# A graph attention kernel: the second eight gathers of a chunk wait for the first product of that chunk's own round

## The chip, the cores and the metric

The kernel runs on one core of one Trainium2 chip. The metric is the device time of one execution in microseconds (us); three executions of the kernel before gave 1527.78, 1528.84 and 1534.06 us, median 1528.84 us.

## What is computed

The reference is one layer of a graph transformer over 3125 nodes of 256 features and 50000 edges, sorted by their target node. Three branches use the normalised nodes: attention along the edges, a linear attention over all nodes, and, after a second normalisation, eight experts of which each token takes one. The change touches only the attention along the edges:

```python
q = (feats @ Wq.T + bq).reshape(bs, NHEAD, HDIM).transpose(1, 0, 2)
k = (feats @ Wk.T + bk).reshape(bs, NHEAD, HDIM).transpose(1, 0, 2)
v = (feats @ Wv.T + bv).reshape(bs, NHEAD, HDIM).transpose(1, 0, 2)
r, c = (edge_index[:, 0], edge_index[:, 1])          # source, target
sim = jnp.einsum('hed,hed->eh', q[:, c, :], k[:, r, :]) * scale
m = jax.ops.segment_max(sim, c, num_segments=bs)
p = jnp.exp(sim - m[c])
attn = p / jax.ops.segment_sum(p, c, num_segments=bs)[c]
agg = jax.ops.segment_sum((attn.T[..., None] * v[:, r, :]).transpose(1, 0, 2).reshape(-1, 256), c, num_segments=bs)
```

Each edge needs the k and v row of its source node. These rows lie in a table in device memory, so they are gathered.

## The kernel before, in words

`graph_layer` runs the stages one after the other. The one at hand is `attention` (L752). The edges are cut into 416 steps of 128 edges, and the steps into 26 chunks of 16 (`U = 16`). One gather (L845, an indirect DMA that GpSimd issues) brings the 128 rows of one step, each of 520 numbers (256 of k, then 8 times 33 of v with a one), into one sixteenth of a slot. There are two slots, `slot[0]` (called `slot` in the rows) and `slot[1]` (called `at_slot`); chunk q goes to slot q mod 2. Gathers 0 to 15 of chunks 0 and 1 are issued elsewhere (`gather_chunk`, L529); those of chunks 2 to 25 come from the loop of L836, which the change touches.

The work goes in rounds. Round n (`body`, on each engine) does two things:

- **The product phase, for chunk n.** TensorE spreads q over the edges of each step (`spread_q`, L1039). VectorE makes eight products of q and k (L981), the j-th over steps 2j and 2j+1 of the chunk, each followed by a sum over the 32 numbers of a head (L902). Between them stand the pieces of the running maximum of chunk n-1 (`chain`), on VectorE, TensorE and ScalarE.
- **The pv phase, for chunk n-1.** For each of its 16 steps VectorE multiplies v by the weights (L1015, "pv"), TensorE sums by target node (L1094), and three steps later VectorE adds the sum to `agg` (L973). The last three additions are made in the next product phase.

Round 0 has no pv phase, and after round 25 comes a last one without products. Rounds 2 to 23 are a loop of 11 turns of two rounds each (`rounds`, L804), so that each engine takes a branch back ahead of rounds 4, 6, 8 and so on to 22.

What a gather waits for: every fourth one waits for `idx_ready` (ScalarE has copied four columns of indices, L854) and for `pv_made`. Both say that chunk q-2 no longer needs this part of the slot, and both come out of the pv phase of round q-1. VectorE in turn waits ahead of product j for `arrived` of steps 2j and 2j+1 (L978):

```python
# VectorE, round n, product j (L978 to L982)
dve.wait_ge(S.arrived[par * 8 + j], 32 * turn + 32)
dve.wait_ge(S.q_spread, 8 * n + j + 1)
wait(dve, S.reduced, 8 * n + j - 1)
dve.tensor_tensor(prod[...], pq[j % 3][...], slot[par][:, 2 * j:2 * j + 2, 0:D], ALU.mult).then_inc(S.prod_made, 1)
```

`prod_made` is counted up by 8 in each round; it was waited for by TensorE (L1037) and by VectorE's own sums (L900) only.

Of the kernel before, what the change touches and what calls it, by code (L numbers as in the profile page):

```python
# [31 lines left out]
U = 16  # L32
# [496 lines left out]
def gather_chunk(pool, m, par, slot):  # L529

    for u in range(U):
        pool.indirect_dma_start(slot[:, u, :], None, m.kv_d,
                                bass.IndirectOffsetOnAxis(ap=m.src_e[:, par, u:u + 1].bitcast(U32), axis=0)).then_inc(m.sem.arrived[par * 8 + u // 2], 16)
# [218 lines left out]
def attention(nc, m):  # L752
# [5 lines left out]
    with ExitStack() as ctx:  # L758
# [35 lines left out]
        S = m.sem  # L794
# [22 lines left out]
        with nc.Block() as block:  # L817
            @block.sync
            def _(sp):
                def body(n, c, nxt, par, turn):  # L820
                    if n is not None:
                        wait(sp, S.hotT_made, n)
                        sp.dma_start(locrow[:, :], loc_c[bass.ds(n, 1), :].to_broadcast([TT, U * 128])).then_inc(S.loc_in, 16)
                rounds(sp, body)

            @block.gpsimd
            def _(pool):
                pool.memset(one[:], 1.0).then_inc(S.at_const, 1)
                pool.memset(row[:], -RESET).then_inc(S.at_const, 1)
                pool.memset(rowb[:], -RESET).then_inc(S.at_const, 1)  # L830
                pool.memset(fall2[:], 1.0).then_inc(S.at_const, 1)

                pool.iota(sign[:, 0:1], pattern=[[0, 1]], base=1, channel_multiplier=-2, allow_small_or_imprecise_dtypes=True).then_inc(S.at_const, 1)
                pool.iota(sign[:, 1:2], pattern=[[0, 1]], base=0, channel_multiplier=1, allow_small_or_imprecise_dtypes=True).then_inc(S.at_const, 1)
                gather_chunk(pool, m, 1, slot[1])
                with pool.Fori(1, CH // 2) as k:  # L836
                    for par in range(2):
                        for u in range(U):
                            if u % 4 == 0:

                                pool.wait_ge(S.idx_ready, 8 * k + 4 * par + u // 4 - 7)
                                pool.nop(nofuse=True)
                                pool.wait_ge(S.pv_made, 2 * U * k + U * par + u + 4 - 2 * U)
                                pool.nop(nofuse=True)
                            pool.indirect_dma_start(slot[par][:, u, :], None, m.kv_d,  # L845
                                                    bass.IndirectOffsetOnAxis(ap=m.idx[:, par, u:u + 1].bitcast(U32), axis=0)).then_inc(S.arrived[par * 8 + u // 2], 16)

# [851 lines left out]
```

## Time and profile before

| | |
|---|---|
| Median of three executions | 1528.84 us (1527.78 to 1534.06) |
| Span of the profiled execution | 1760.6 us; the page gives no other time of that execution |
| Busy share of that span | TensorE 59%, VectorE 56%, ScalarE 25%, GpSimd 30% |
| Granted TensorE clock, mean | 0.75 of full speed |
| Gathers of L845 | 384, together 366 us of GpSimd |
| VectorE idle ahead of the additions L973 | 282.7 us, of which 223.5 us put down to "remote" |
| Stretch of the attention rounds | 287 to 1312 us of the span |

The profiled execution took longer than the others: its span is 231.8 us over their median. A row of the timeline is an instruction (or several merged) with its start, its length, and in brackets how long its engine had been idle before it and what released it.

### The profile page before, as it was taken

The numbers are of one execution on the slowest core, as the hardware profiler recorded it, in microseconds if no ns is written. First come the engines' busy times: TensorE is split into PE (matmuls) and PEld (weight loads), VectorE is DVE, ScalarE is ACT, GpSimd is POOL, SyncE is SP. The second block draws the span as 40 slices with busy tenths as digits, with TensorE's granted clock in tenths as the row PEclk, the third lists the DMA queues.
The fourth block names the chain that finished last, engine by engine and source line by source line (L and its number), as shares of the span: only waits on it lengthen the run. The fifth ranks groups of instructions, "written<-read, shape, count | busy, mean of one in ns | idle before, by whom it ended". The sixth has DMA issues, their size and how long they took to land. (4 is left out here: it accounts for less than half of the span.)

```text
span 1760.6 us, 21501 instructions
## 1 busy us (share of the span) xinstructions
PE 1037.2 (59%) x4059; PEld 679.8 (39%) x4060; DVE 980.2 (56%) x2602; ACT 432.1 (25%) x1253; POOL 536.9 (30%) x608
## 2 busy tenths in 40 slices
PE   0489473555555555455655555555568706999950
PEld 0255342333333333333433333333345704676730
DVE  5479865766666566666666666666687400000017
ACT  1222251222222222222222222222232401212111
POOL 1234434333333343334333333434300060000024
PEclk9999666766666676767677767766669557999985
DMA  4622404333444444434433334444400024424214
GB/s 141 130 73 64 130 1 132 109 109 110 121 117 122 112 129 119 126 109 119 119 114 109 109 114 115 131 120 131 116 25 0 0 70 134 141 83 138 85 36 122
DMA packets 86497, 179.78 MB, mean 102 GB/s; under 512 B 14979, under 2 KB 51909, under 8 KB 86413
## 3 DMA queue, kind: packets, MB, share of 16 engines
q0 software_dynamic: 39872, 117.67, 24.5%
q1 hardware_dynamic: 42125, 57.30, 10.2%
q10 hardware_dynamic: 4416, 4.01, 0.7%
q14 instruction: 70, 0.57, 0.1%
q8 instruction: 14, 0.23, 0.1%
HBM read 157.65 MB, written 21.63 MB: 102 GB/s over the span
## 5 line engine op out<-in xcount | busy, mean ns | idle before, releaser
L1094 PE MATMUL at_pa<-at_pv,at_hot 128*125 128x264 f32 x832 | 326.5, 534 | 247.3 <-DVE agg L973 143.5
L973 DVE TENSOR_TENSOR agg<-agg,at_pa 125x264 f32 x416 | 177.3, 426 | 284.4 <-remote 223.5
L1094 PEld LDWEIGHTS at_pa<-at_pv,at_hot 128*125 128x125 f32 x832 | 193.8, 259 | 340.9 <-issue 282.0
L845 POOL DMA_INDIRECT at_slot<-kv_d,idx x192 | 183.0, 953 | 317.9 <-DVE at_pv L1015 192.0
L845 POOL DMA_INDIRECT slot<-kv_d,idx x192 | 182.9, 953 | 306.4 <-DVE at_pv L1015 165.7
L1039 PE MATMUL at_pq<-q,at_hotT 125*128 x1248 | 217.8, 316 | 38.8 <-DVE agg L1026 22.8
L1039 PEld LDWEIGHTS at_pq<-q,at_hotT 125*128 125x128 bf16 x1248 | 137.0, 111 | 111.8 <-issue 58.9
L1419 DVE TENSOR_TENSOR yb<-xp,b 128x256 f32<-128x256 f32 (+1 forms) x32 | 13.6, 425 | 270.6 <-PE xp L1450 270.6
L902 DVE TENSOR_REDUCE at_sc<-at_prod 128x16 f32<-128x512 f32 x208 | 139.2, 669 | 0.0
L860 ACT ACTIVATE at_habs<-iota_w,nloc_e 128x125 f32<-128x125 f32 x416 | 131.1, 386 | 0.2 <-issue 0.2
L854 ACT ACTIVATE idx<-src_e 128x4 int32 (+1 forms) x100 | 20.5, 205 | 439.1 <-DVE at_pv L1015 418.6
L1450 PE MATMUL xp<-w,hm 128*128 128x256 f32 (+1 forms) x512 | 112.5, 380 | 1.0 <-ACT hm L1404 0.8
L1475 POOL DMA_INDIRECT cb_y<-y_d,slot_i x25 | 33.0, 1318 | 257.1 <-PEq L1470 249.8
L1441 PE MATMUL xp<-hT,w 128*128 128x489 f32 x256 | 108.4, 582 | 0.7 <-ACT hT L1396 0.7
L1450 PEld LDWEIGHTS xp<-w,hm 128*128 128x128 f32 (+1 forms) x512 | 94.2, 185 | 18.0 <-ACT hm L1404 1.6
L981 DVE TENSOR_TENSOR at_prod<-at_pq,slot 128x512 f32<-128x512 f32 x104 | 71.1, 684 | 39.3 <-issue 22.2
L864 ACT ACTIVATE at_hot<-at_habs,one_col 128x500 f32<-128x500 f32 x104 | 74.0, 712 | 47.1 <-PE at_pa L1094 42.2
L1015 DVE TENSOR_TENSOR at_pv<-slot,at_pp 128x264 f32<-128x264 f32 x208 | 84.8, 423 | 0.0
L1015 DVE TENSOR_TENSOR at_pv<-at_slot,at_pp 128x264 f32<-128x264 f32 x208 | 84.8, 423 | 0.0
L1404 ACT ACTIVATE hm<-xp,b 128x489 f32<-128x489 f32 x64 | 42.9, 670 | 163.1 <-PE xp L1441 163.1
L981 DVE TENSOR_TENSOR at_prod<-at_pq,at_slot 128x512 f32<-128x512 f32 x104 | 71.0, 682 | 11.8 <-PE at_pq L1039 6.9
L1441 PEld LDWEIGHTS xp<-hT,w 128*128 128x128 f32 x256 | 49.3, 193 | 55.6 <-issue 48.8
(295 smaller groups left out, 1408.4 us busy)
## 6 DMA issues: line engine op xcount, KB each, us to landing
w<-in_w SPq DMA_DIRECT2D x16, 1024.0 KB, 7.3
at_locrow<-loc_d SPq DMA_DIRECT2D x26, 500.0 KB
slots_d<-slot SPq DMA_DIRECT2D x7, 512.0 KB
kv_d<-vst SPq DMA_DIRECT2D x25, 128.9 KB
base<-in_x SPq DMA_DIRECT2D x5, 625.0 KB
kv_d<-kst SPq DMA_DIRECT2D x25, 125.0 KB
slot<-kv_d,idx POOLq DMA_INDIRECT x192
at_slot<-kv_d,idx POOLq DMA_INDIRECT x192
```

Source lines behind the costliest of these rows:

```text
L845: pool.indirect_dma_start(slot[par][:, u, :], None, m.kv_d, bass.IndirectOffsetOnAxis(ap=m.idx[:, par, u:u + 1].bitcast(U32), axis=0)).the ...
L860: last = act.activation(habs[:, u % 4, :], m.iota_w[:, :], ACT.Abs, bias=at(m.nloc_e, c)[:, u:u + 1])
L864: act.activation(hot[:, 4 * (g % 2):4 * (g % 2) + 4, :], habs[:, :, :], ACT.Relu, bias=m.one_col[:, 0:1], scale=-1.0).then_inc(S.hot_made, 1)
L902: dve.tensor_reduce(sc[:, :, 2 * j:2 * j + 2].rearrange("p h i -> p i h"), prod[:, j % 2, :, :].rearrange("p i (h d) -> p i h d", h=H), X, ...
L973: dve.tensor_tensor(dst, dst, pa[u % 3][:, 0:H * VW].rearrange("p (h c) -> p h c", h=H), ALU.add).then_inc(S.added, 1)
L981: dve.tensor_tensor(prod[:, j % 2, :, :], pq[j % 3][:, :].rearrange("p (i d) -> p i d", i=2), slot[par][:, 2 * j:2 * j + 2, 0:D], ALU.mult ...
L1015: dve.tensor_tensor(pv[:, u % 4, :, :], slot[1 - par][:, u, D:KV].rearrange("p (h c) -> p h c", h=H), spread(ph[:, :, u], 2, VW), ALU.mult ...
L1039: mm = pe.matmul(pq[j % 3][:, (u % 2) * D:(u % 2 + 1) * D], hotT[:, u, :], at(m.q3, window)[:, part, :], start=(part == 0), stop=(part == 2))
L1094: pe.matmul(pa[u % 3][:, 0:H * VW], hot[:, u % 8, :], pv[:, u % 4, :, :].rearrange("p h c -> p (h c)"), start=True, stop=True).then_inc(S. ...
L1404: act.activation(hm[:, f, 0:CAP], p1[f % 2][:, 0:CAP], ACT.Relu, bias=at(b1, e)[:, f:f + 1]).then_inc(S.hm_made, 1)
L1441: mm = pe.matmul(p1[f % 2][:, 0:CAP], w1[par][:, c, f * 128:(f + 1) * 128], hT[par][:, c, 0:CAP], start=(c == 0), stop=(c == 1))
L1450: mm = pe.matmul(p2[i % 2][0:sizes[i], 0:D], hm[:, f, 128 * i:128 * i + sizes[i]], w2[par][:, f, :], start=(f == 0), stop=(f == FC - 1))
```

## The change

In the loop of GpSimd, ahead of gather 8 of a chunk (`u == U // 2`), a third wait is put behind the two that were there. Chunk q is 2k + par, so the value is 8q + 1: the first of the eight products of round q has been made.

```diff
@@ attention, block.gpsimd
                                 pool.wait_ge(S.pv_made, 2 * U * k + U * par + u + 4 - 2 * U)
                                 pool.nop(nofuse=True)
+                                if u == U // 2:
+
+                                    pool.wait_ge(S.prod_made, 16 * k + 8 * par + 1)
+                                    pool.nop(nofuse=True)
                             pool.indirect_dma_start(slot[par][:, u, :], None, m.kv_d,
```

GpSimd, in the loop, gathers 4 to 11 of a chunk of slot 0, before (one row of DMAs holds three like the one above it):

```order
L843 REGISTER_ALU [waits idx_ready]
L845 DMA slot<-kv_d,idx 128x520 [waits pv_made]
L845 DMA slot<-kv_d,idx 128x520 x3
L841 REGISTER_ALU
L843 REGISTER_ALU [waits idx_ready]
L845 DMA slot<-kv_d,idx 128x520 [waits pv_made]
L845 DMA slot<-kv_d,idx 128x520 x3
```

The same place with the change, where all lines from here on are four higher:

```order
L843 REGISTER_ALU [waits idx_ready]
L849 DMA slot<-kv_d,idx 128x520 [waits pv_made]
L849 DMA slot<-kv_d,idx 128x520 x3
L841 REGISTER_ALU
L843 REGISTER_ALU [waits idx_ready]
L847 ISA [waits pv_made]
L849 DMA slot<-kv_d,idx 128x520 [waits prod_made]
L849 DMA slot<-kv_d,idx 128x520 x3
```

Gather 8 has got the wait for `prod_made`, and the wait for `pv_made` stands on an empty instruction ahead of it. Nothing else is moved, on this engine or another; gathers 9 to 15 stand behind gather 8 as before.

## Rows read from the trace of the kernel before

**Rows 1.** The page: span, and busy time, share and count of each engine

```profile
span 1760.6 us, 21501 instructions
PE 1037.2 (59%) x4059; PEld 679.8 (39%) x4060; DVE 980.2 (56%) x2602; ACT 432.1 (25%) x1253; POOL 536.9 (30%) x608
```

**Rows 2.** Groups of instructions of VectorE, 287 to 1312 us: count, busy, mean ns, idle before

```profile
L973 DVE TENSOR_TENSOR agg<-agg,at_pa 125x264 f32 x400 | 170.4, 426 | 282.7 <-remote 223.5 <-issue 30.0 <-PE at_pa L1094 22.1
...
L981 DVE TENSOR_TENSOR at_prod<-at_pq,slot 128x512 f32<-128x512 f32 x104 | 71.1, 684 | 39.3 <-issue 22.2 <-PE at_pq L1039 13.0
```

**Rows 3.** Timeline of VectorE, round 11 (first and last product, first pvs), then round 12

```profile
709.83 0.68 DVE L981 TENSOR_TENSOR at_prod<-at_pq,at_slot 128x512 f32<-128x512 f32 x1
...
723.18 0.69 DVE L981 TENSOR_TENSOR at_prod<-at_pq,at_slot 128x512 f32<-128x512 f32 x1
...
727.92 1.44 DVE L1015 TENSOR_TENSOR at_pv<-slot,at_pp 128x264 f32<-128x264 f32 x4
...
739.33 0.43 DVE L973 TENSOR_TENSOR agg<-agg,at_pa 125x264 f32 x1 [2.80 <-remote]
...
747.87 0.43 DVE L973 TENSOR_TENSOR agg<-agg,at_pa 125x264 f32 x1 [7.77 <-remote]
...
752.65 0.69 DVE L981 TENSOR_TENSOR at_prod<-at_pq,slot 128x512 f32<-128x512 f32 x1 [3.00 <-PE at_pq L1039]
...
765.20 0.69 DVE L981 TENSOR_TENSOR at_prod<-at_pq,slot 128x512 f32<-128x512 f32 x1
```

**Rows 4.** Timeline of GpSimd: chunk 12's gathers 0, 1, 11, then 12 to 15

```profile
730.62 0.95 POOL L845 DMA_INDIRECT slot<-kv_d,idx  x1 [15.16 <-DVE at_pv L1015]
731.88 0.95 POOL L845 DMA_INDIRECT slot<-kv_d,idx  x1 [0.30 <-issue]
...
744.44 0.95 POOL L845 DMA_INDIRECT slot<-kv_d,idx  x1 [0.30 <-issue]
750.54 0.95 POOL L845 DMA_INDIRECT slot<-kv_d,idx  x1 [5.16 <-ACT idx L854]
...
754.31 0.95 POOL L845 DMA_INDIRECT slot<-kv_d,idx  x1 [0.30 <-issue]
```

**Rows 5.** Timeline of VectorE, round 25, where no gather is left: its pv phase

```profile
1293.19 1.44 DVE L1015 TENSOR_TENSOR at_pv<-slot,at_pp 128x264 f32<-128x264 f32 x4
...
1304.19 0.42 DVE L973 TENSOR_TENSOR agg<-agg,at_pa 125x264 f32 x1
```

**Rows 6.** Timeline of VectorE at 589 and 791 us: the first products of rounds 8 and 13

```profile
589.07 0.69 DVE L981 TENSOR_TENSOR at_prod<-at_pq,slot 128x512 f32<-128x512 f32 x1 [3.73 <-PE at_pq L1039]
...
791.33 0.42 DVE L973 TENSOR_TENSOR agg<-agg,at_pa 125x264 f32 x1
791.67 0.69 DVE L981 TENSOR_TENSOR at_prod<-at_pq,at_slot 128x512 f32<-128x512 f32 x1
```

**Rows 7.** Timeline of ScalarE at 729 us: the copy of indices ahead of chunk 12's gathers

```profile
729.50 0.20 ACT L854 ACTIVATE idx<-src_e 128x4 int32 x1 [4.12 <-DVE at_pv L1015]
```

**Rows 8.** Page, DMA issues: a GpSimd indirect DMA, us from issue to landing

```profile
slots_d<-q,rt_put POOLq DMA_INDIRECT x25, 3.7
```

**Rows 9.** Windows: stretch, its us, busy us of PE, PEld, DVE, ACT, POOL, clock, DMA share, GB/s

```profile
756.00:757.00 1.00, 1.00 (x7) 0.74 (x5) 0.90 (x3) 0.97 (x4) 0.00 (x0) 0.50 0.90 258
757.00:757.50 0.50, 0.50 (x4) 0.18 (x2) 0.50 (x2) 0.44 (x1) 0.00 (x0) 0.50 0.36 142
757.50:758.00 0.50, 0.32 (x3) 0.10 (x1) 0.47 (x4) 0.00 (x0) 0.00 (x0) 0.50 0.00 0
```

## The prediction

> **What bounds the kernel now.** I began with the page's head: a span of 1760.6 us with no engine busy over 59% of it [rows 1], so no engine is the limit throughout and the waits count. The change sits in the attention rounds (287 to 1312 us), so I read VectorE's groups there. It works almost without a break but for two groups: the additions L973 have 282.7 us of idle time ahead of them, and the first products of the rounds on slot 0 have 39.3 us [rows 2]. In the timeline of a round one sees where [rows 3]: two pauses late in the pv phase, 2.80 and 7.77 us, and 3.00 us ahead of the product that opens round 12. Nowhere does a product wait for a gather.
>
> The two pauses coincide with the train of gathers: gathers 0 to 11 of chunk 12 start from 730.62 to 744.44 [rows 4], and VectorE goes on at 747.87. It is tempting to see in them what the change is about. But the runs that count have a median of 1528.84 us, which is 231.8 us less than the span [rows 1], and whatever lies around the span only makes the gap larger. Almost the same amount, 223.5 us, is the idle time put down to "remote" [rows 2]. Outside the attention rounds I found no idle group of VectorE of unknown cause. So I read the pauses as something that belongs to the profiled execution, and the timed round as one without them. All that follows is made on that round; its differences are laid on the median, not on the span.
>
> **The timed round.** Let P be the start of the first product of a round.
> - The last product starts 13.35 us after P in round 11 and 12.55 us after P in round 12 [rows 3]; the first pv 18.1 us after P in round 11 (727.92 - 709.83) [rows 3].
> - Without pauses, the first pv to the last addition of a pv phase takes 11.00 us, as in round 25, where no gather runs (1304.19 - 1293.19) [rows 5]. The next product can start 0.34 us later, as 791.67 follows 791.33 [rows 6]. So P comes 11.34 us after the first pv.
> - Ahead of rounds 4, 6, ... 22, ten in all, VectorE takes the loop's branch and is idle for 2.7 to 3.73 us before the product [rows 3, 6]; the group row has them together, 39.3 us including smaller waits [rows 2]. The product's operand from TensorE was spread in the round before, so I put this down to the branch. Then P comes 14 us or more after the first pv.
> - Gather 0 starts 2.70 us after the first pv (730.62 - 727.92) [rows 3, 4], and gathers follow each other at 1.256 us (12 starts, 0 to 11, in 13.82 us) [rows 4]. So GpSimd would be free for gather 8 at 2.70 + 8 x 1.256 = 12.75 us after the first pv.
>
> **What the change adds, step by step.** It adds one wait and one empty instruction per chunk, 24 times. The instructions cost nothing: gathers 4 and 8 carry two such waits today and the spacing is no wider, 0.30 us of gap each [rows 4]. GpSimd's sequencer gets to them while the gather before is under way; if that cover went, a few tenths of a us per chunk would be bare.
>
> What the wait costs depends on when its product is made. A product takes 0.69 us [rows 3]. From the end of what GpSimd waits for to its gather 0.92 us pass: the copy of indices ends at 729.70 [rows 7] and the gather starts at 730.62 [rows 4]. The bounds of this wake-up are the 0.30 us of a gather that waits for nothing [rows 4] and some 1.1 us. I take 0.9, as it is the same engine and the same kind of wait. So gather 8 starts no earlier than P + 0.69 + 0.9 = P + 1.6.
>
> Behind gather 8 stand gathers 9 to 15. Gather 15 starts 7 x 1.256 = 8.8 us after gather 8, at P + 10.4. How long does it take to land? The row of another GpSimd indirect DMA says 3.7 us from issue to landing [rows 8]. The windows bound it from below: gather 15 of chunk 12 started at 754.31 [rows 4], and traffic ends between 757.00 and 757.50 [rows 9], that is after 2.7 to 3.2 us, before the semaphore. I take 3.7, and 3.0 to 4.2 as bounds. Gather 15 has then landed at P + 14.1. Who waits for it is VectorE, ahead of the last product, which would start at P + 12.55 to P + 13.35. Behind that product stand its sum, the end of the chain and the whole pv phase, with no slack on VectorE, so a late last product lengthens the round by as much. The products before it are safe: gather 13 lands at P + 11.6, product 6 starts at about P + 11.2 to 12.0; gather 11 at P + 9.1, product 5 at P + 9.3 to 10.1.
>
> *Rounds 4 to 22, even, ten of them.* Before: gather 8 starts 12.75 us after the first pv, P is at 14.1 or later, so gather 15 lands at 12.75 + 8.8 + 3.7 = 25.2, or P + 11.1 and before the product's P + 12.55. Hidden. With the change: P + 14.1, late by 1.55 us. Ten times this is 15.5 us.
>
> *The other fourteen chunks.* P is 11.34 us after the first pv, so P + 1.6 = 12.94 against 12.75 before: gather 8 starts 0.2 us later. The last product waits for gather 15 here already in the timed round (P + 13.9 against P + 13.35), and now 0.2 us longer: 2.8 us in all. No row of before shows that wait, since the pauses move P away from the gathers; it is an inference.
>
> *A gain to set against it.* The branch idle was 3.73 us in round 8 [rows 6], whose P followed the last gathers of its chunk closely, and 2.7 to 3.0 us in the others. Gathers beside a branch may thus cost it some 0.8 us. With the change GpSimd pauses there, but the last of the first eight gathers, started at 11.5, lands at 15.2 us after the first pv, so most of the traffic stays. Between 0 and 0.8 us in each of ten rounds, I take 0.3: 3 us less.
>
> **The sum:** 15.5 + 2.8 - 3 = +15 us on 1528.84, so 1544 us, slower by 1.0%. With landing at 3.0 us and wake-up at 0.3 the ten rounds cost 0.25 us each, and the total is +3 us or less; with landing at 4.2 and wake-up at 1.1 the ten cost 2.25 us and the fourteen 0.4, with no gain at the branch: +28 us, 1557 us.
>
> On the landing time the Trainium skill says less than the rows do. "DMA: Bandwidth & Descriptors", section "Anatomy of one DMA — SWDGE (gpsimd) path", fits a GpSimd DMA with 2.0 us plus its bytes over 436 GB/s. For 128 rows of 520 numbers of 4 bytes, 266 KB, that gives an estimate of 2.6 us, by which gather 15 would land at P + 13.0, the ten rounds would lose 0.45 us each, the fourteen nothing, and the total would be about 1530 us (4.5 us of loss less 3 of gain). The trace has traffic still 2.7 us after such a gather started [rows 4, 9], so I keep the rows' value, but the rule is one reason more for the rival that follows.
>
> **The rivals.**
> - *Hidden after all, 1530 us (1525 to 1535).* The timed execution is quicker than the profiled one, and GpSimd's pace may be too. At 1.1 us from gather to gather, and a landing of 3.2 us, gather 15 lands at P + 1.6 + 7.7 + 3.2 = P + 12.5, just in time. For it speaks that 232 us of the profiled time are missing from the timed one; against it that gather after gather takes the same 0.95 us plus 0.30, whatever goes on beside it [rows 4].
> - *Part of the pauses is real, faster, about 1515 us.* The pauses come with twelve gathers in a train; the four of the end of a chunk cause none [rows 3, 4]. If a train of eight is too short for them as well, the change takes away what the timed execution has of them. How much can that be? All idle time ahead of L973 is 282.7 us [rows 2]; 231.8 of it, or more, is gone in the timed execution. Of the remaining 51 us, at about 1 us in each of 26 rounds, half is what TensorE causes; at most 25 us are left. All of them gone, and the last product late as above, gives 1544 - 25 = 1519 us; with the last product in time, 1505. It decides from some 15 us of real pauses on. For it: nothing else in the rows would be improved by the change. Against it: the arithmetic leaves little.
> - *Late in every round, 1567 us.* If P is late in the other fourteen rounds as well, because in the timed execution TensorE's spread or an addition holds up the first product by over 1.4 us, each of 24 rounds loses 1.6 us: +38 us. The rows show no such wait there (791.67 follows 791.33 without a gap) [rows 6].
>
> **How the numbers follow.** A measurement of this kernel can tell about 0.5% (7.6 us) from no change. My forecast, slower by 15 us, has a chance of 0.45; hidden 0.27; faster 0.18; late in every round 0.10. The forecast's own range is 1536 to 1557. The range for 8 in 10 takes in the forecast, the hidden case and the upper half of the faster case: 1517 to 1557; it leaves out the lower half of the faster case and the last rival. Chances: faster by over 0.5% 0.18, within 0.5% 0.27, slower 0.55.
>
> **What would show it.** In the profile of the changed kernel gather 8 should start 1.6 us after the start of its round's first product, with the idle time before it put down to VectorE's product L981; gathers 8 to 15 should follow at 1.256 us. The last product (its line is now L985) should show idle time released by the gather's DMA, P + 14 instead of P + 12.55. The pauses of the pv phase should be shorter there, as the train ends after eight, by about 5 us per round (four gathers of 1.256), and pauses may turn up in the product phase, where there now is a train of eight; so the span may well fall while the timed runs get slower. The step on the last product is wrong if its time from P is unchanged; the reading of the pauses is wrong if the timed median falls by more than 25 us.

## The result and the profile after

The changed kernel takes 1549.51 us (median of four runs, 1541.65 to 1549.69) against 1528.31 us, a ratio of 1.0125 with a 95% interval of 1.0097 to 1.0152. It is slower by about 19 us (15 to 23 by the interval); the two medians stand 21.2 us apart.

The page's head and its groups for the gathers and the products, of the changed kernel:

```profile
span 1547.7 us, 21549 instructions
PE 992.2 (64%) x4059; PEld 653.4 (42%) x4060; DVE 977.4 (63%) x2602; ACT 432.0 (28%) x1253; POOL 539.3 (35%) x608
...
L977 DVE TENSOR_TENSOR agg<-agg,at_pa 125x264 f32 x416 | 175.9, 423 | 36.4 <-PE at_pa L1098 21.9
...
L985 DVE TENSOR_TENSOR at_prod<-at_pq,slot 128x512 f32<-128x512 f32 x104 | 71.3, 685 | 62.2 <-DMA slot<-kv_d,idx 19.8
...
L985 DVE TENSOR_TENSOR at_prod<-at_pq,at_slot 128x512 f32<-128x512 f32 x104 | 71.1, 683 | 26.7 <-DMA at_slot<-kv_d,idx 20.4
...
at_slot<-kv_d,idx POOLq DMA_INDIRECT x192, 3.7
```

The span is 213 us below that of [rows 1], though the kernel is slower. The idle time ahead of the additions, 282.7 us in [rows 2], is 36.4 us: the two pauses of the pv phase are not there. The kernel before has to be profiled once more before the two can be compared. That was the first experiment.

### The profile page after: what moved, and what is told of

The parts are those of the page before. It is cut to its first block and busy times, and to the rows that moved or that the text cites. A ratio compares the mean times of both kernels' runs of the same rounds, so it can differ in the third digit from the quotient of the medians.

```text
span 1547.7 us, 21549 instructions
## 1 busy us (share of the span) xinstructions
PE 992.2 (64%) x4059; PEld 653.4 (42%) x4060; DVE 977.4 (63%) x2602; ACT 432.0 (28%) x1253; POOL 539.3 (35%) x608
## 3 DMA queue, kind: packets, MB, share of 16 engines
q1 hardware_dynamic: 42125, 57.30, 11.6%
## 5 line engine op out<-in xcount | busy, mean ns | idle before, releaser
L1098 PE MATMUL at_pa<-at_pv,at_hot 128*125 128x264 f32 x832 | 283.0, 483 | 12.7 <-DVE at_pv L1019 12.4
L1098 PEld LDWEIGHTS at_pa<-at_pv,at_hot 128*125 128x125 f32 x832 | 174.4, 235 | 89.2 <-issue 31.5
L977 DVE TENSOR_TENSOR agg<-agg,at_pa 125x264 f32 x416 | 175.9, 423 | 36.4 <-PE at_pa L1098 21.9
L1062 PE MATMUL at_pp<-ident,at_pT 128*128 128x128 f32 x26 | 12.3, 475 | 117.7 <-ACT at_pT L887 117.7
```

The costliest lines, as they stand in the source:

```text
L977: dve.tensor_tensor(dst, dst, pa[u % 3][:, 0:H * VW].rearrange("p (h c) -> p h c", h=H), ALU.add).then_inc(S.added, 1)
L1098: pe.matmul(pa[u % 3][:, 0:H * VW], hot[:, u % 8, :], pv[:, u % 4, :, :].rearrange("p h c -> p (h c)"), start=True, stop=True).then_inc(S. ...
```

## The experiments

**The kernel before once more.** No edit.

> The kernel before, unchanged, for a second profile. Theory A (the changed kernel is slower because gather 15 lands late only in the ten rounds behind the loop's branch): a span near 1526 us if the two pauses of the first profile were of that execution alone; then the last product starts 12.5 to 12.8 us after the first one in rounds 4, 6 ... 22, with no wait for a gather, and 13.9 to 14.3 us after it in the other rounds, released by the gather's DMA. Rival B (the wait costs something in every round): the last product starts at about 12.6 to 13.4 us in all rounds, and 14.1 us only with the change. Rival C (the pauses belong to this kernel): a span near 1760 us again.

Measured: 1528.64 us, span 1526.9 us. VectorE, round 12: the first pv of round 11, the last addition, the first and the last product.

```profile
625.86 1.44 DVE L1015 TENSOR_TENSOR at_pv<-slot,at_pp 128x264 f32<-128x264 f32 x4
...
636.49 0.42 DVE L973 TENSOR_TENSOR agg<-agg,at_pa 125x264 f32 x1
...
640.10 0.69 DVE L981 TENSOR_TENSOR at_prod<-at_pq,slot 128x512 f32<-128x512 f32 x1 [3.20 <-PE at_pq L1039]
...
652.67 0.69 DVE L981 TENSOR_TENSOR at_prod<-at_pq,slot 128x512 f32<-128x512 f32 x1
```

GpSimd in the same execution, chunk 12: gathers 0, 8 and 15.

```profile
628.55 0.95 POOL L845 DMA_INDIRECT slot<-kv_d,idx  x1 [10.47 <-DVE at_pv L1015]
...
638.61 0.95 POOL L845 DMA_INDIRECT slot<-kv_d,idx  x1 [0.30 <-issue]
...
647.40 0.96 POOL L845 DMA_INDIRECT slot<-kv_d,idx  x1 [0.30 <-issue]
```

So the pauses belonged to one execution. No later profile has them, of this kernel or of ten others; what made them stays open. Gather 8 starts 12.75 us after the first pv, the figure that was worked out, and 1.5 us before the first product. The last product does not wait: gather 15 starts 5.27 us ahead of it.

The changed kernel, the same places, VectorE:

```profile
633.02 1.44 DVE L1019 TENSOR_TENSOR at_pv<-slot,at_pp 128x264 f32<-128x264 f32 x4
...
644.05 0.42 DVE L977 TENSOR_TENSOR agg<-agg,at_pa 125x264 f32 x1
648.38 0.69 DVE L985 TENSOR_TENSOR at_prod<-at_pq,slot 128x512 f32<-128x512 f32 x1 [3.91 <-issue]
...
660.36 0.69 DVE L985 TENSOR_TENSOR at_prod<-at_pq,slot 128x512 f32<-128x512 f32 x1 [0.70 <-DMA slot<-kv_d,idx]
662.59 0.69 DVE L985 TENSOR_TENSOR at_prod<-at_pq,slot 128x512 f32<-128x512 f32 x1 [0.81 <-DMA slot<-kv_d,idx]
```

And GpSimd, gathers 7, 8 and 15:

```profile
644.53 0.95 POOL L849 DMA_INDIRECT slot<-kv_d,idx  x1 [0.30 <-issue]
649.85 0.95 POOL L849 DMA_INDIRECT slot<-kv_d,idx  x1 [4.37 <-DVE at_prod L985]
...
658.66 0.95 POOL L849 DMA_INDIRECT slot<-kv_d,idx  x1 [0.30 <-issue]
```

GpSimd now stands idle for 4.37 us and starts gather 8 at P + 1.47 (P is again the start of the round's first product). Gather 15 starts 8.81 us later, and the last two products wait for the DMA. The last product starts at P + 14.21 instead of P + 12.57.

From the timelines of all rounds with gathers I worked out these means, in us after the first product of the round:

| | rounds | gather 8 starts | gather 15 starts | last product | first pv | idle ahead of the first product |
|---|---|---|---|---|---|---|
| before, behind the branch | 10 | -1.65 | 7.20 | 12.55 | 17.33 | 3.48 |
| changed, behind the branch | 10 | 1.47 | 10.41 | 14.28 | 19.07 | 3.50 |
| before, others | 14 | 1.60 | 10.42 | 14.35 | 19.07 | 0.00 |
| changed, others | 14 | 1.71 | 10.55 | 14.50 | 19.22 | 0.00 |

The whole change is in the first pair of lines: 1.74 us ten times. In the other rounds gather 8 came 1.6 us after the first product in the kernel before too, and the last product waited for gather 15 already.

**The wait without its effect.**

```diff
-                                    pool.wait_ge(S.prod_made, 16 * k + 8 * par + 1)
+                                    pool.wait_ge(S.prod_made, 16 * k + 8 * par - 7)
```

> The added wait and empty instruction stay, but the value is 8 lower, so that it is met a round earlier and never blocks. Theory A: the time of the kernel before, 1528 us, within 5 us. Rival B1 (the added instructions or the wait's register arithmetic cost): 1545 to 1550 us, as the changed kernel.

Measured: 1527.35 us, ratio 1.0003 (0.9988 to 1.0019). The added instructions are free within 2 us; what costs is waiting.

**The wait for one half of the chunks.**

```diff
-                                if u == U // 2:
+                                if u == U // 2 and par == 0:
```

> The wait is made only for the even chunks (slot 0), whose rounds 4 to 22 follow the branch. Theory A: the whole loss, 1544 to 1550 us. Rival B (a cost in each round, from GpSimd pausing or from transfers moved into the product phase): half of it, about 1538 us.

Measured: 1546.92 us, ratio 1.0128 (1.0088 to 1.0167): the whole loss. And with `par == 1` instead:

> The wait is made only for the odd chunks (slot 1), whose rounds follow without a branch. Theory A: the time of the kernel before, 1528 to 1532 us. Rival B: half of the loss, about 1538 us.

Measured: 1527.95 us, ratio 1.0003 (0.9991 to 1.0015): none of it. The loss belongs to the even chunks, ten of whose twelve rounds follow the branch. These two runs do not rule out a fixed cost per pause of the gathers, though, since in the odd chunks there is hardly a pause: GpSimd's idle time ahead of gather 8 is 0.30 to 0.49 us there, against 0.30 for a gather that waits for nothing, and 1.9 to 4.2 us in the ten rounds of the run with `par == 0`. The wait at gather 4, below, settles that.

**The wait at another gather.**

```diff
-                                if u == U // 2:
+                                if u == 12:
```

> The wait stands ahead of gather 12 instead of gather 8. Theory A: gather 12 starts at P + 3.7 us anyway behind the straight rounds and P + 0.3 us behind the branch, so it is held there from 0.3 to about P + 1.5 us. Gather 15 then lands at P + 1.5 + 3 x 1.256 + 3.6 = P + 8.9 us, in time for a product at P + 12.5: the time of the kernel before, 1526 to 1531 us. Rival B (any pause of the gathers costs): up to 1550 us.

Measured: 1526.93 us, ratio 0.9997 (0.998 to 1.0014), the time that was expected, but not for the reason that was. GpSimd, gathers 11 and 12 of chunk 12, and VectorE's first product of round 12:

```profile
641.00 0.95 POOL L849 DMA_INDIRECT slot<-kv_d,idx  x1 [0.30 <-issue]
642.25 0.95 POOL L849 DMA_INDIRECT slot<-kv_d,idx  x1 [0.30 <-issue]
...
638.71 0.69 DVE L985 TENSOR_TENSOR at_prod<-at_pq,slot 128x512 f32<-128x512 f32 x1 [3.18 <-PE at_pq L1043]
```

Gather 12 starts at P + 3.54 here and at P + 2.47 or later in every round behind the branch, not at the expected P + 0.3, and its idle time is 0.30 or 0.31 us in all 24 chunks. So this wait was always met before GpSimd reached it. The run repeats the one whose wait has no effect, and says nothing of a pause that blocks and still costs nothing.

Then ahead of gather 4, `if u == 4:`.

> The wait stands ahead of gather 4. Theory A: gather 15 starts at P + 1.5 + 11 x 1.256 = P + 15.3 and lands at P + 18.9 us, in all 24 rounds. The last product moves from 12.55 (ten rounds) and 14.1 us (fourteen) to 18.9: 10 x 6.35 + 14 x 4.8 = 131 us, so about 1660 us. Rival B (a fixed cost of a pause behind the branch): 1550 us.

Measured: 1661.4 us in one run, 133 us above the kernel before beside it, where 131 were expected. VectorE, one round of it: first product, then the third and the last.

```profile
623.09 0.69 DVE L985 TENSOR_TENSOR at_prod<-at_pq,slot 128x512 f32<-128x512 f32 x1 [2.68 <-PE at_pq L1043]
...
629.61 0.69 DVE L985 TENSOR_TENSOR at_prod<-at_pq,slot 128x512 f32<-128x512 f32 x1 [3.04 <-DMA slot<-kv_d,idx]
...
642.38 0.69 DVE L985 TENSOR_TENSOR at_prod<-at_pq,slot 128x512 f32<-128x512 f32 x1 [1.23 <-DMA slot<-kv_d,idx]
```

The last product stands at P + 19.29 here, and at P + 19.24 in the mean of the ten rounds and P + 19.34 in that of the fourteen. GpSimd now pauses in all 24 chunks, for 4.8 to 8.5 us. By the table the last product is 6.69 us later ten times and 4.99 us later fourteen times, 137 us, and the idle time at the branch is 0.66 us shorter ten times: 130 us, of 133 measured. Hardly anything is left for a fixed cost per pause; one of 2 us in each chunk would have given 48 us by itself. Within some 3 us the pauses cost what they make the last product late.

**Without the branch.** Only VectorE's rounds are written out, in both kernels; the other engines keep the loop.

```diff
-            with eng.Fori(1, CH // 2 - 1) as k:
-                body(2 * k, 2 * k - 1, 2 * k + 1, 0, k)
-                body(2 * k + 1, 2 * k, 2 * k + 2, 1, k)
+            if unroll:
+                for k in range(1, CH // 2 - 1):
+                    body(2 * k, 2 * k - 1, 2 * k + 1, 0, k)
+                    body(2 * k + 1, 2 * k, 2 * k + 2, 1, k)
+            else:
+                with eng.Fori(1, CH // 2 - 1) as k:
+                    body(2 * k, 2 * k - 1, 2 * k + 1, 0, k)
+                    body(2 * k + 1, 2 * k, 2 * k + 2, 1, k)
...
-                rounds(dve, body)
+                rounds(dve, body, True)
```

> The kernel before, with VectorE's eleven loop turns written out, so that VectorE takes no branch between rounds. Theory A: the idle time ahead of the first product goes in ten rounds (10 x 3.4 = 34 us less), but then gather 15 is late for the last product there as in the other rounds (10 x 1.55 = 15 us more): 1528 - 34 + 15 = 1509 us. Rival D (the idle time is TensorE's spread, as the releaser in the profile says, and not VectorE's branch): 1528 us.

Measured: 1504.32 us, ratio 0.9844 (0.9823 to 0.9866). VectorE, the start of a round that used to follow the branch:

```profile
626.33 0.42 DVE L978 TENSOR_TENSOR agg<-agg,at_pa 125x264 f32 x1
626.67 0.69 DVE L986 TENSOR_TENSOR at_prod<-at_pq,slot 128x512 f32<-128x512 f32 x1
```

The idle time is gone, though the profile of the kernel before names TensorE's L1039 as what ended it in round 12. TensorE's program is the same in both. So the idle time belongs to VectorE's own turn of the loop, and the releaser named in the row did not set it. Writing out the loop also leaves out what the loop computes about its counter (20454 instructions in the page against 21501), and no run parts that from the branch itself; "the branch" below means the two together. The last product has moved to P + 14.57 there (mean of ten), near the 14.1 that were expected. The gain is 24 us and not 19. From first pv to first pv the ten rounds are 1.91 us shorter, 19 us in all, and the other fourteen are 0.30 us shorter as well (29.89 us against 30.19), for which I have no reason.

> The changed kernel with VectorE's turns written out. Theory A: without the branch the wait is met when GpSimd gets to it (P + 1.5 against P + 1.4 us), so the change costs next to nothing: within 5 us of the unrolled kernel before, 1509 to 1514 us. Rival B (the wait costs wherever it is): 20 us above the unrolled kernel before.

Measured: 1506.13 us, ratio 0.9852 (0.9832 to 0.9872), 1.8 us above the unrolled kernel before, and the intervals overlap. Without the branch the added wait costs nothing that can be told.

**Gathers freed earlier.** If gather 15 sets the round, the train should leave earlier. ScalarE copies the indices ahead of the pv phase, and gathers 0 to 3 wait each for its own pv.

```diff
-                                pool.wait_ge(S.pv_made, 2 * U * k + U * par + u + 4 - 2 * U)
+                            if u < 4 or u % 4 == 0:
+                                pool.wait_ge(S.pv_made, 2 * U * k + U * par + (u + 1 if u < 4 else u + 4) - 2 * U)
                                 pool.nop(nofuse=True)
...
-                    act.wait_ge(S.pv_made, U * c + 4 * q + 4)
```

> The kernel before, with gather 0 freed earlier: ScalarE copies the indices before the pv phase, and gathers 0 to 3 wait each for its own pv instead of all for the fourth. Gather 0 then starts about 1.3 us after the first pv instead of 2.7 us. Theory A: in the fourteen rounds without a branch the last product waits 1.0 us for gather 15 (14.1 against 12.6 us after the first product); 1.3 us earlier takes nearly all of it: 14 x 1.3 = 18 us less, 1510 us. Rival B (gather 15 does not set the round): 1528 us.

Measured: 1512.68 us, ratio 0.9893 (0.9873 to 0.9914). In the fourteen rounds gather 15 starts at P + 9.10 instead of 10.42 and the last product at P + 13.02 instead of 14.35; in the ten behind the branch, where there was room, the last product stays at 12.56.

> Both: gathers freed 1.3 us earlier, and VectorE's loop written out. Theory A: the branch's idle time goes (34 us) and the last product waits in no round (14 x 1.3 = 18 us): 1528 - 34 - 18 = 1476 us. If gather 15 is still late by some tenths of a us in each round, up to 1490 us.

Measured: 1474.27 us (1469.44 to 1476.44), ratio 0.9637 (0.9608 to 0.9666), against 1529.56 us of the kernel before beside it. VectorE's first pv of one round, then the first and the last product of the next, with what is left of the wait:

```profile
602.36 1.44 DVE L1020 TENSOR_TENSOR at_pv<-slot,at_pp 128x264 f32<-128x264 f32 x4
...
613.40 0.68 DVE L986 TENSOR_TENSOR at_prod<-at_pq,slot 128x512 f32<-128x512 f32 x1
...
626.18 0.69 DVE L986 TENSOR_TENSOR at_prod<-at_pq,slot 128x512 f32<-128x512 f32 x1 [0.45 <-DMA slot<-kv_d,idx]
```

GpSimd's first gather for it starts 1.20 us after the first pv, 2.70 in [rows 3, 4]:

```profile
603.56 0.95 POOL L851 DMA_INDIRECT slot<-kv_d,idx  x1 [8.53 <-DVE at_pv L1020]
```

It is the fastest of all, 3.6% under the kernel before and some 5% under the changed one, which was timed in another session.

## Why the prediction was right

**The pauses.** I took them for something of the profiled execution and reckoned with a round without them. That was right: the same kernel gave a span of 1526.9 us without one. I argued it from 231.8 us between span and median and 223.5 us of "remote". The rival of real pauses falls with it. The prediction also said that the span may well fall, because shorter trains of gathers would shorten the pauses. The span did fall, but that bears out nothing: the pauses are gone in the kernel before too, with its trains of sixteen.

**The term that carried the sum.** "Late by 1.55 us. Ten times this is 15.5 us." It measured 1.74 us, 17.4 in all, and it comes from the wait for gather 15, as was worked out. Of its parts, gather 8 was put at P + 1.6 and starts at P + 1.47. Gather 15 was put at P + 10.4 and starts at P + 10.41. The last product follows it by 3.87 us, and 3.7 was taken. I called the product before it safe, though the prediction's own figures (gather 13 landed at P + 11.6, the product at P + 11.2 to 12.0) did not say so; it waits 0.60 us in the mean. That adds nothing, as the last product starts 3.8 to 4.0 us after gather 15 in each of the ten rounds. That the loss lies in the even chunks alone is shown by the waits for half the chunks, and the table puts it in the ten rounds behind the branch.

**The other fourteen.** "0.2 us longer: 2.8 us in all." The first pv is 0.15 us later, 2.1 us in all, which is within what two executions differ by. The experiment on the odd chunks says zero within 2 us. The inference that VectorE waits for gather 15 there in the kernel before, though no row of [rows 1 to 9] had it, holds: 1.13 us at each last product.

**The gain at the branch.** "I take 0.3: 3 us less." This step failed. The idle time behind the branch is 3.48 us before and 3.50 us after. The reasoning that traffic makes the branch dear fits two other executions: with the wait at gather 4, where GpSimd falls silent well before the branch, the idle time is 2.82 us, and in the first profile, whose pauses moved most of these rounds away from the gathers, 2.90 us. Neither run changed the traffic alone. With the wait at gather 8 the last of the first eight gathers is under way when VectorE branches, and the idle time is all there. I saw this and still took a third of the gain; it should have been nothing. Without the term the sum is 18 us, and the spans show 20.8. From first pv to first pv the ten rounds are 1.91 us longer and the fourteen 0.07 us, 20 us in all. The forecast of 15 us was thus low mostly by these 3 us, and for the rest by the ten rounds, where 1.91 us stand against the 1.55 us of the sum.

**The landing time.** The rows' 3.7 us stands against the estimate of 2.6 us from the Trainium skill ("DMA: Bandwidth & Descriptors", "Anatomy of one DMA — SWDGE (gpsimd) path"). The page of the changed kernel has 3.7 us for these gathers, so the trace does not agree with the estimate if it is counted from the start of the instruction. Counted from its end, 0.95 us later, 2.75 us are left, close to 2.6. By the page's figure counted from the start the loss would have been 1.5 us in all; that and the rival built on it fall. GpSimd's pace was nearly the same in all executions, 1.257 to 1.262 us in the mean from gather to gather within a train, the first profile included, so the other half of that rival, a quicker pace, falls too.

**Late in every round.** Not so: in none of the fourteen rounds without a branch ahead of them did the first product wait.

## What to carry to other kernels

A wait put ahead of a train of transfers cost here what it delayed the last of them, less the time by which that one used to be early. This has to be worked out for each kind of round apart: here ten rounds were delayed by 3.2 us with 1.5 us to spare, and in fourteen the wait was met within 0.1 us of when it was reached. If the time of a profiled execution is far from the others, look at which idle time makes up the difference before believing any row, and profile again. Where a loop's branch on the critical engine costs 3.5 us, writing out the loop of that engine alone is worth trying.

## What the runs showed of the hardware

- A loop's branch, with what the loop computes at it, costs VectorE 3.5 us of idle time in the mean of ten beside gathers (3.2 to 4.0 us in the kernel before), and 2.8 us where the gathers had stopped (2.7 to 3.0 us, wait at gather 4). The Trainium skill, "Runtime: NRT & Kernel Launch", section "Instruction fetch mechanics", says that a taken branch out of the window at hand waits for a transfer of the target's instructions; idle time that goes with the branch and is shorter where there was less traffic agrees with it, though no run shows the fetch itself.
- Gathers of 266 KB follow each other at 1.26 us, whether 4, 8, 12 or 16 of them go in a train. The pages give 3.7 to 3.8 us from issue to landing, and a product that waits for the last gather starts 3.7 to 4.0 us after that gather's start in the mean.
- One execution of the kernel before took 1760.6 us by its span, with VectorE and TensorE both idle for about 10 us in each round late in the pv phase. Eleven other profiled executions of this kernel and its variants had none of that, trains of 16 gathers included; what made it stays open.
